# Transformer block on eight cores: values of the cross-attention as plain float32 products

## The diff under test

Ranges 0 and 1 of V2 become two plain float32 products each, read straight from the loaded context and the loaded weight. The four tiles of rounded copies and remainders, the instructions that make them, and their four semaphores are gone. Nothing else in the order of any engine is altered.

```diff
-        ctx_high, ctx_low = sb("ctx_high", [128, 2, CTX], F32R), sb("ctx_low", [128, 2, CTX], F32R)
-        wv2_high, wv2_low = sb("wv2_high", [128, 2, SPLIT2], F32R), sb("wv2_low", [128, 2, SPLIT2], F32R)
...
             def context_values(n):
                 col, width = VN[n]
                 free("V2", n)
-                cols = slice(col, col + width)
-                if n < 2:
-                    pe.wait_ge(wv2_split, n + 1)
-                    terms = [(x[:, c, :], w[:, c, cols]) for c in range(2) for x, w in ((ctx_high, wv2_high), (ctx_high, wv2_low), (ctx_low, wv2_high))]
-                else:
-                    pe.wait_ge(ld_wv2_last, 16)
-                    terms = [(ctxT[:, c, 0:CTX], wv2_last[:, c, :]) for c in range(2)]
+                pe.wait_ge(ld_wv2 if n < 2 else ld_wv2_last, 16)
+                terms = [(ctxT[:, c, 0:CTX], wv2_in[:, c, col:col + width] if n < 2 else wv2_last[:, c, :]) for c in range(2)]
                 products(bank("V2", n)[0:CTX, 0:width], terms).then_inc(*fills("V2", n))
...
-            def high_values(n):
-                act.wait_ge(ld_wv2, 16)
-                cols = slice(VN[n][0], VN[n][0] + VN[n][1])
-                nc.scalar.activation(wv2_high[:, :, cols], wv2_in[:, :, cols], ACT.Copy).then_inc(wv2_high_done, 1)
...
             for g in range(GROUPS - 1):
                 heads(1, g)
-            for n in range(2):
-                high_values(n)
             heads(1, GROUPS - 1)
...
-            def low_values(n):
-                if n == 0:
-                    dve.wait_ge(ctx_low_done, 1)
-                dve.wait_ge(wv2_high_done, n + 1)
-                cols = slice(VN[n][0], VN[n][0] + VN[n][1])
-                nc.vector.tensor_tensor(wv2_low[:, :, cols], wv2_in[:, :, cols], wv2_high[:, :, cols].bitcast(F32), ALU.subtract).then_inc(wv2_split, 1)
...
-            dve.wait_ge(ld_k0, 16)
-            dve.wait_ge(ld_k1, 16)
-            nc.vector.tensor_copy(ctx_high[:, :, :], ctxT[:, :, 0:CTX]).then_inc(ctx_high_done, 1)
...
             high_tail(WFF)
-            for n in range(2):
-                low_values(n)
             normalise(1)
...
-            pool.wait_ge(ctx_high_done, 1)
-            nc.gpsimd.tensor_tensor(ctx_low[:, :, :], ctxT[:, :, 0:CTX], ctx_high[:, :, :].bitcast(F32), ALU.subtract).then_inc(ctx_low_done, 1)
```

More of the change, by code:

```diff
@@ L159, in two_layers @@
         residual_ready = sem("residual_ready")
-        ctx_high_done, ctx_low_done, nT_high_done, nT_low_done = (sem(n) for n in ("ctx_high_done", "ctx_low_done", "nT_high_done", "nT_low_done"))
-        wv1_high_done, wv1_split, wv2_high_done, wv2_split = (sem(n) for n in ("wv1_high_done", "wv1_split", "wv2_high_done", "wv2_split"))
+        nT_high_done, nT_low_done = (sem(n) for n in ("nT_high_done", "nT_low_done"))
+        wv1_high_done, wv1_split = (sem(n) for n in ("wv1_high_done", "wv1_split"))
         y_done, stored = sem("y_done"), sem("stored")
```

## The program it belongs to

```python
x = L0_xattn(x, ctx)                      # 20 heads of 8, 77 text keys, residual
n = layer_norm(x, ln1_g, ln1_b)
x = x + attention(n, n, ...)              # 20 heads of 64, 128 keys
n = layer_norm(x, ln2_g, ln2_b)
x = x + attention(n, context, ...)        # 20 heads of 64, 77 keys
x = geglu_ff(layer_norm(x, ln3_g, ln3_b), ...) + x

def attention(x, ctx, wq, wk, wv, wo, bo):
    q, k, v = x @ wq, ctx @ wk, ctx @ wv  # wv of the cross-attention: 256 x 1280
    attn = softmax(q k^T * 64 ** -0.5)    # per head
    return (attn @ v) @ wo + bo
```

## The kernel as it stood

| | |
|---|---|
| time, median of 3 | 87.39 us (87.25 to 87.43) |
| span of the profiled execution, core 1, the slowest | 85.1 us |
| spans of the eight cores | 81.7 to 85.1 us |
| busy share PE, PEld, DVE, ACT, POOL | 84%, 71%, 61%, 48%, 42% |
| rounded weight, ScalarE (L599), 2 ranges | 2.0 us |
| remainder of the weight, VectorE (L767), 2 ranges | 2.4 us |
| rounded context, VectorE (L803) | 0.6 us |
| remainder of the context, GpSimd (L907) | 0.5 us |

### Its profile

The page is one execution under the profiler, slowest core; times in us unless marked ns, Lnnn a source line. Parts: engine busy times, 40 slices in busy tenths (PEclk is TensorE's granted clock), DMA queues, the critical chain, the costliest instruction groups (busy, mean ns, idle before and its releaser), DMA issues.

```text
span 85.1 us, 1575 instructions; the slowest of 8 cores (81.7 to 85.1 us)
## 1 busy us (share of the span) xinstructions
PE 71.8 (84%) x528; PEld 60.6 (71%) x528; DVE 51.9 (61%) x120; ACT 40.9 (48%) x148; POOL 35.4 (42%) x36
## 2 busy tenths in 40 slices
PE   5599987967949999609999999959999999958980
PEld 5485755837949899607887698639997779847970
DVE  3965978440779770594376589775778952074530
ACT  2311699911435761078657374214198831532610
POOL 7992005990450899036436940492035610020000
PEclk9999999999999999995699999999999999999999
DMA  0977789999999999999997100000000000000001
GB/s 3 242 179 196 143 168 249 357 298 355 296 244 284 295 245 264 394 333 275 218 226 186 57 4 0 8 0 0 0 0 0 0 0 8 0 0 0 0 0 39
DMA packets 6550, 11.84 MB, mean 139 GB/s; under 512 B 528, under 2 KB 4656, under 8 KB 6544
## 3 DMA queue, kind: packets, MB, share of 16 engines
q1 hardware_dynamic: 6352, 11.56, 51.5%
q10 hardware_dynamic: 192, 0.19, 0.7%
HBM read 11.67 MB, written 0.08 MB: 138 GB/s over the span
## 4 chain that ended last, share of the span: by engine, by line
PE 35%; DMA 27%; ACT 11%; issue 11%; DVE 8%; POOL 2%; SPq 2%; POOLq 1%
DMA raw_tails<-in_tails 27%; PE bank L238 11%; ACT probs L551 9%; PE bank L285 5%; PE bank L379 5%; PE bank L272 4%; PE bank L319 3%; PE bank L299 3%; DVE scaling L784 2%; DVE nmax L685 2%; PE bank L386 2%; PE bank L531 2%; POOL probs L889 2%; ACT wtail L594 1%; DVE wtail L760 1%
## 5 line engine op out<-in xcount | busy, mean ns | idle before, releaser
L551 ACT ACTIVATE probs<-bank,nmax 128x77 f32<-128x77 f32 (+1 forms) x44 | 14.5, 351 | 10.0 <-DVE nmax L685 10.0
L901 POOL TENSOR_TENSOR wtail<-raw_tails,wtail 32x640 fp32r<-32x640 f32 x10 | 15.3, 1534 | 4.2 <-DVE wtail L760 3.4
L889 POOL TENSOR_TENSOR probs<-probs,recip 128x512 f32<-128x512 f32 (+1 forms) x10 | 8.7, 869 | 14.2 <-DVE recip L703 14.2
L272 PE MATMUL bank<-k,qT 128*128 128x256 f32 (+1 forms) x40 | 9.5, 372 | 3.0 <-ACT qT L570 3.0
L379 PE MATMUL bank<-nT,w 128*128 128x128 f32 x80 | 11.7, 283 | 0.4 <-issue 0.4
L379 PEld LDWEIGHTS bank<-nT,w 128*128 128x128 f32 x80 | 10.5, 191 | 0.8 <-issue 0.6
L685 DVE TENSOR_REDUCE nmax<-bank 128x4 f32<-128x308 f32 (+1 forms) x15 | 8.1, 544 | 4.6 <-PE bank L272 3.6
L285 PE MATMUL bank<-second,probs 128*77 128x128 f32 (+1 forms) x60 | 9.1, 280 | 0.9 <-ACT probs L551 0.9
L272 PEld LDWEIGHTS bank<-k,qT 128*128 128x128 f32 x40 | 6.8, 206 | 3.8 <-issue 3.1
L551 ACT ACTIVATION_READ_ACCUMULATOR probs<-bank,nmax 128x1 f32 x44 | 9.4, 214 | 0.0
L285 PEld LDWEIGHTS bank<-second,probs 128*77 128x77 f32 (+1 forms) x60 | 6.7, 145 | 3.2 <-ACT probs L551 1.5
(11 more groups left out here) (113 smaller groups left out, 136.5 us busy)
## 6 DMA issues: line engine op xcount, KB each, us to landing
w<-in_w SPq DMA_DIRECT2D x4, 640.0 KB, 16.0
raw_tails<-in_tails SPq DMA_DIRECT2D x5, 480.0 KB, 12.2
wo<-in_wo SPq DMA_DIRECT2D x2, 800.0 KB, 15.8
wk<-in_wk SPq DMA_DIRECT2D x1, 1280.0 KB, 15.6
wk<-in_wv SPq DMA_DIRECT2D x1, 1024.0 KB, 13.1
k<-in_w SPq DMA_DIRECT2D x1, 640.0 KB, 10.2
w<-in_w SPq DMA_DIRECT2D x1, 400.0 KB, 11.9
second<-in_second SPq DMA_DIRECT2D x1, 384.0 KB, 7.9
```

The costliest lines, as they stand in the source:

```text
L272: done = nc.tensor.matmul(dst[:, 2 * m * keys:2 * (m + 1) * keys].rearrange("p (o n) -> p o n", o=2), qT[:, 2 * g + m, :], k[:, 2 * g + m, ...
L551: done = nc.scalar.activation(probs[:, g, c], bank("S", a, g)[:, c], ACT.Exp, bias=nmax[:, a, g, j:j + 1], accum_out=total[:, a, g, j:j + 1])
L889: nc.gpsimd.tensor_tensor(p, p, recip[:, a, g, :].unsqueeze(2).broadcast_to([128, 4, keys]), ALU.mult).then_inc(norm_done, 1)
L901: nc.gpsimd.tensor_tensor(wtail[64:96, w, cols], raw_tails[64:96, w % 4, cols], wtail[64:96, w, cols].bitcast(F32), ALU.subtract).then_inc ...
```

## A guess before measuring

TensorE was taken to bound both places, with a wait behind it in one. 87.39 + 0.34 (range 1) + 0 (range 0 absorbed, other engines' work) = 87.73 us; predicted 87.72 us, range 87.42 to 87.95.

## Timing with the edit

The kernel now needs 1.1% more time.

The change makes the kernel slower: 88.12 us (median of 20 executions) against 87.34 us for the kernel before (20 executions in the same comparison), ratio 1.0108 with a 95% interval of 1.0078 to 1.0138. The medians lie 0.78 us apart; the ratio makes it 0.94 us on 87.34. The forecast was 0.34.

The account below looks back on a forecast made before the run.

Parts of the forecast that it names:

- range 1 sits in a stretch where TensorE has no slack: V2 range 1, between transposes: everything up to the third normalisation moves by 0.34 us; slower by over 0.2% given 0.67.
- Range 0 is absorbed: V2 range 0, ahead of the turned tokens: its extra 0.34 us fits into 1.06 us of TensorE idle time.
- The work taken off the other engines gives nothing back: Subtractions end at 53.23, statistics start at 53.41 on the output product's release; context copies have slack behind them: gain 0.
- the sum, 87.39 + 0.34 + 0: Whole kernel: 87.39 us before, 0.34 us more for range 1, 0 from the rest, making 87.73 us.
- the 8.4 us that the forecast had looked at: From 65.90 to 74.30: TensorE busy for 8.40 of 8.40 us at full clock, transposes, heads and output product without a wait.

## Afterwards

### Why the prediction had the direction right and the size wrong

**The main cause, as forecast: range 1 sits in a stretch where TensorE has no slack.** The forecast said that two plain products of 512 columns take 1.72 us where six float32r products took 1.38, that is 0.34 us more, and that nothing behind them can absorb it. The trace after has 1.71 us for the two products, and 2.15 instead of 1.83 us from the transposes ahead to those behind. From the statistics of the second normalisation to the end, called the last stretch here, every profiled core whose clock does not fall in it takes 29.9 to 30.0 us instead of 29.6 to 29.7. With range 1 alone made plain, all copies kept, the kernel has this whole 0.33 us, and its mean over executions (87.54 us) is that of the full change on the same chip (87.55 us), where the kernel before had 86.51 us, 1.03 us less (0.46 to 1.61). That range 1 causes the loss is shown. Of its size 0.33 us are TensorE's own time; the rest is the step that failed, below.

The page "FP8 and Floating Point Precision" of the Trainium skill, in its section "TensorE Precision Notes", says that a true float32 product takes four passes through the array. The trace agrees nearly: 0.855 us for each plain product, 0.23 us for each float32r product of the same 512 columns, a factor of 3.7. So three float32r products (0.69 us) are cheaper than the one plain product that replaces them.

**Range 0 is absorbed, as forecast.** It too takes 0.33 us more, but TensorE waits there for VectorE's scaling, and its idle time shrinks from 1.06 to 0.73 us. With range 0 alone made plain, the last stretch stays at 29.6 to 29.7 us and the mean is 86.59 us, against 86.51.

**The work taken off the other engines gives nothing back, as forecast.** With the new products and all copies and remainders still made, the last stretch is the same 29.9 to 30.0 us as in the full change, and the mean was 87.52 us against 87.55; executions scatter so much that these two means alone would leave room for 0.7 us either way. The 2.4 us of subtractions on VectorE had ended 0.18 us before TensorE released the statistics; now VectorE idles there.

**The step that failed: the sum, 87.39 + 0.34 + 0.** It put everything beyond TensorE's 0.34 us in range 1 at nothing: as if the clock stayed at full speed behind the 8.4 us that the forecast had looked at, and as if the slowest of eight cores moved by as much as one core. One core did move so: at equal mean clock the cores are 0.37 us (clock 1.00) and 0.32 us (0.98) slower. The slowest core moved by 1.0 us (0.7 to 1.4). With it goes a larger share of cores at a mean clock of 0.96, 12.5% instead of 5.5%, and a core at 0.96 takes about 1.9 us more than one at 0.98. The split of the 1.0 us is worked out rather than measured: the slowest core took 84.65 us before, with 0.33 us on every core it would take 84.98 us, and eight cores drawn at random from the old spans plus 0.33 us, but with the new shares of clocks, have a slowest one of 85.32 us; measured were 85.67 us. So the direct cost makes about a third of the 1.0 us, the additional falls another third, and the last third stays unexplained. The range of 87.42 to 87.95 us was narrow as well for a kernel whose 20 executions lay between 85.48 and 91.16 us.

**Falls of the clock at the end of the kernel.** In three of 32 profiled cores with the plain range 1, and in none of 16 with the old one, the clock fell to 0.50, 1.2 GHz, in the last stretch. The fall came some 2 to 3 us behind TensorE's idle time of 0.98 us ahead of the third turned tokens, which are the normalised, transposed tokens that the feed-forward part reads. It lasted about 3.5 us and made the last stretch 1.6 us longer. That idle time in this place can make the clock fall is shown: opened to 1.87 us by leaving out the four small products of zeros with which the kernel keeps TensorE busy there, it gave such falls in 8 of 16 cores, and 2.6 us on the median of the kernel before. That the 0.98 us made the three is likely, but not shown: filled to 0.31 us with seven such products, no core of 24 fell, which could be chance beside 3 of 48. The page "TensorE: Matmul & The Clock Gate" of the Trainium skill says, in the section "What's actually happening", that the gate's observation runs free and does not restart with the kernel. The traces fit that, in that the same idle time of 0.98 us is followed by a fall in one core of a chip and not in the seven others; no run here tests it.

**What stays open.** That a plain range 1 makes these falls likelier is not shown. It would fit three of 32 against none of 16, and the shares at 0.96, which are 4 of 96 cores where the plain kernels have the idle time filled. But a mean clock of 0.96 does not tell where the falls are, one profiled core with the old range 1 had it from a single long fall around 40 us, and with the idle time opened the old and the new kernel had 29 of 64 cores each at 0.96 or less. Filling the idle time under the plain products saved 0.54 us, with an interval that reaches past zero. With it filled on both sides the plain products cost 0.54 us (0.03 less to 1.12 more), which does not tell 0.33 from 1.0 us. In none of the three profiled executions with such a fall was that core the slowest. The loss of 1.0 us itself is clear of the scatter; how it is made up beyond the 0.33 us is settled only in part.

### What to carry to other kernels

Before replacing split float32r products by one plain product, compare TensorE's time for the same columns, 3 x 0.23 against 0.855 us for 512 columns here, and ask of each place whether TensorE waits there; work saved on engines that already end before their consumer was worth nothing here. On eight cores the metric is the slowest core: look at the spans and clocks of all cores in many executions, since a cost of 0.3 us per core stood beside 1.0 us on the slowest. Short waits of TensorE ahead of a dense stretch can be worth filling: without the four small products of zeros at the end of this kernel it took 2.6 us more. Filling the 0.98 us that they leave gave the kernel before no gain clear of the scatter (the mean changed by -0.25 us, interval -0.68 to +0.21).

### What was not expected of the hardware

- An idle time of TensorE of only 0.98 us, in a stretch otherwise nearly dense (one more pause of 0.38 us), was followed by the granted clock at 0.50 in 3 of 48 cores. One of 1.87 us did it in 8 of 16, one of 0.31 us in none of 24.
- A fall costs about the same wherever it comes in this kernel: 31.5 instead of 29.9 us for the last stretch, and 14.7 to 14.95 us instead of 13.3 us from the end of TensorE's long wait at about 37 us to the second statistics (48 profiled cores with one fall there, 37 without). With the idle time at the end opened most late falls lasted about twice as long, and cost up to 3.0 us (32.64 instead of 29.6 us).
- 51 of the 88 profiled cores, over all kernels, have a fall around 40 us, with a wait of 1.9 to 4.2 us. The length of the wait does not settle it: cores that had waited 1.91 us fell, and one that had waited 2.96 us did not. Over all executions with the old range 1 the cores at a mean clock of 1.00 have a mean span of 81.3 us, those at 0.98 have 83.2 us, those at 0.96 have 85.1 us.
